# Experts as three float32r products instead of one float32 product, with the bias as a seventh matmul

## The diff under test

Each expert weight is split into a part rounded to float32r and its float32r remainder. GpSimd does it in the first attention batch, for four experts at a time in a buffer that SyncE refills when the split of the four before is counted; the rounded parts go to DRAM, because their later place in SBUF still holds keys and queries, and are loaded back in the last batch. The turned rows are split as well, ScalarE copying the rounded part and VectorE taking the remainder. A tile is then six float32r matmuls (rounded x rounded, remainder x rounded, rounded x remainder, two chunks each), after a matmul of two rows of ones with the two parts of the bias, which SyncE loads for every tile. ScalarE copies the sum out of PSUM. Three tiles are turned ahead in place of two.

```diff
+            def split_weights(e):
+                half, at = e // 2 % 2, e % SPLITS
+                if e == 2:
+                    pool.wait_ge(be_stored, 32)
+                wait(pool, hi_stored[half], 32 * (e // SPLITS))
+                pool.wait_ge(we_loaded, 16 * SPLITS * (e // SPLITS + 1))
+                nc.gpsimd.tensor_copy(split[:, at], raw[:, at]).then_inc(hi_rounded, 1)
+                pool.wait_ge(hi_rounded, e + 1)
+                nc.gpsimd.dma_start(we_hi[e].rearrange("k p d -> p k d"), split[:, at].bitcast(F32)).then_inc(hi_stored[half], 16)
+                nc.gpsimd.tensor_tensor(we_t[:, e], raw[:, at], split[:, at].bitcast(F32),
+                                        ALU.subtract).then_inc(weights_split, 1)
+            for e in range(NX):
+                split_weights(e)
...
+            def load_weights(some):
+                wait(sp, weights_split, SPLITS * some)
+                for at in range(SPLITS):
+                    sp.dma_start(raw[:, at], we[SPLITS * some + at].rearrange("(k p) o -> p k o", p=P)).then_inc(we_loaded, 16)
+            load_weights(0)
...
-                if b == 1:
-                    for e in range(g * NX // NG, (g + 1) * NX // NG):
-                        sp.dma_start(we_t[:, e], we[e].rearrange("(k p) o -> p k o", p=P)).then_inc(we_loaded, 16)
+                if b == 0 and g < 3:
+                    load_weights((1, 2, 4)[g])
...
                     if not (last and g == NG - 1):
                         place_max(NG * b + g + 2, (g + 1) % NG)
+                    if (b, g) == (0, 2):
+                        load_weights(3)
                     if not last:
                         sp.wait_ge(out_done, ST * (NG * b + g + 1))
                         load_stack(sp, b + 1, g)
                         load_bulk(b, g)
...
                     if not (last and g == NG - 1):
                         move_attn(sp, b, g)
+                    if last and g < NG - 1:
+                        load_rounded(g)
...
+            def load_bias(n):
+                ph = phase(n)
+                if n == 0:
+                    sp.wait_ge(be_stored, 32)
+                    sp.wait_ge(keyed_done, 5 * UNITS * NG * B)
+                if n == START[ph]:
+                    sp.wait_ge(expert_ready, ph + 1)
+                wait(sp, made, n - BIASES + 1)
+                e = looked_up(sp, expert_tab, whose, n, (NX - 1, NX - 1))
+                sp.dma_start(biases[:, n % BIASES].bitcast(F32),
+                             be_parts[bass.ds(e, 1)].rearrange("o r d -> (o r) d")).then_inc(bias_loaded[n % BIASES], 16)
...
             for n in range(ROWS_IN):
                 load_rows(n)
+            for n in range(BIASES):
+                load_bias(n)
             for n in range(ALL):
                 store_rows(n)
+                if n + BIASES < ALL:
+                    load_bias(n + BIASES)
                 if n + ROWS_IN < ALL:
                     load_rows(n + ROWS_IN)
...
             def copy_proj(c, t, at):
                 act.wait_ge(proj_done, LT * c + t + 1)
                 wait(act, norm_turned, 2 * (c - 1))
+                if c == 0:
+                    act.wait_ge(weights_split, NX)
...
-                nc.scalar.activation(rows_t[:, n % ROWS_T, :], psum[:, TURNED[n % 2], 0:D], ACT.Copy).then_inc(rows_copied, 1)
+                nc.scalar.activation(rows_hi[:, n % ROWS_T], psum[:, TURNED[n % AHEAD], 0:D], ACT.Copy).then_inc(rows_copied, 1)
+
+            def copy_made(n):
+                act.wait_ge(made, n + 1)
+                wait(act, made_stored[n % ROWS_OUT], 16 * (n // ROWS_OUT))
+                nc.scalar.activation(rows_out[:, n % ROWS_OUT], psum[:, MADE[n % 2], 0:D], ACT.Copy).then_inc(made_copied, 1)
...
-            def add_expert(n):
-                if n == 0:
-                    dve.wait_ge(be_loaded, 16)
-                dve.wait_ge(made, n + 1)
-                wait(dve, made_stored[n % ROWS_OUT], 16 * (n // ROWS_OUT))
-                e = looked_up(dve, expert_tab, taken, n, (NX - 1, NX - 1))
-                nc.vector.tensor_tensor(rows_out[:, n % ROWS_OUT, :].unsqueeze(1), psum[:, MADE[n % 2], 0:D].unsqueeze(1),
-                                        be_rows[:, bass.ds(e, 1), :], ALU.add).then_inc(made_copied, 1)
+            def split_rows(n):
+                dve.wait_ge(rows_copied, n + 1)
+                nc.vector.tensor_tensor(rows_lo[:, n % ROWS_T], psum[:, TURNED[n % AHEAD], 0:D],
+                                        rows_hi[:, n % ROWS_T].bitcast(F32), ALU.subtract).then_inc(rows_split, 1)
...
-                pe.wait_ge(rows_copied, n + 1)
                 wait(pe, made_copied, n - 1)
-                for k in range(KC):
-                    last = nc.tensor.matmul(psum[:, MADE[n % 2], 0:D], rows_t[:, n % ROWS_T, k * P:(k + 1) * P],
-                                            we_t[:, bass.ds(e, 1), k, :], start=(k == 0), stop=(k == KC - 1))
+                pe.wait_ge(bias_loaded[n % BIASES], 16 * (n // BIASES + 1))
+                nc.tensor.matmul(psum[:, MADE[n % 2], 0:D], two_ones[:], biases[:, n % BIASES], start=True, stop=False)
+                pe.wait_ge(rows_split, n + 1)
+                for m, (a, w, k) in enumerate(TERMS):
+                    rows = (rows_lo if a else rows_hi)[:, n % ROWS_T, k * P:(k + 1) * P]
+                    last = nc.tensor.matmul(psum[:, MADE[n % 2], 0:D], rows, (we_t if w else hi_t)[:, bass.ds(e, 1), k, :],
+                                            start=False, stop=(m == len(TERMS) - 1))
```

More of the change, by code:

```diff
@@ L33 @@
 TOP_K = 2
+STACK = HP * (S + L) // D
+SPLITS = 4
 Q_SLABS = (0, 0, 1)
@@ L66, in mixed_kernel @@
         wo_t = kept("wo_t", [P, KC, D], F32)
-        k_stack = kept("k_stack", [P, NG, HP, S], F32R)
+        stacks = kept("stacks", [P, SPLITS * KC + NG * STACK, D], F32R)
+        by_group = stacks[:, SPLITS * KC:].rearrange("p (g n) d -> p g (n d)", g=NG)
+        k_stack = by_group[:, :, 0:HP * S].rearrange("p g (h s) -> p g h s", h=HP)
+        q_stack = by_group[:, :, HP * S:HP * (S + L)].rearrange("p g (h l) -> p g h l", h=HP)
         v_stack = kept("v_stack", [P, NG, ST, GH * VW], F32)
-        q_stack = kept("q_stack", [P, NG, HP, L], F32R)
         stack_loaded = [whole.enter_context(nc.semaphore(f"stack_loaded{g}")) for g in range(NG)]
@@ L209, in _ @@
                 at = u * ROWS + MROW
-                sp.dma_start(k_stack[at:at + 2].rearrange("p g h s -> p (g h s)").rearrange(
-                    "p (n l) -> p n l", l=P).bitcast(F32),
-                    one_row[:].unsqueeze(1).to_broadcast([2, NG * HP * S // P, P])).then_inc(ones_set, 16)
+                for g in range(NG):
+                    sp.dma_start(k_stack[at:at + 2, g].rearrange("p h s -> p (h s)").rearrange(
+                        "p (n l) -> p n l", l=P).bitcast(F32),
+                        one_row[:].unsqueeze(1).to_broadcast([2, HP * S // P, P])).then_inc(ones_set, 16)
             batch(1)
@@ L220, in _ @@
                 batch(b)
-            sp.wait_ge(ones_set, 32)
+            sp.wait_ge(ones_set, 32 * NG)
         @block.gpsimd
@@ L502, in attend_and_feed @@
     PHASE = (0, 0, 0, 1)
-    TURNED, MADE = (0, 1), (2, 7)
-    ROWS_IN, ROWS_T, ROWS_OUT, FETCHED = 8, 3, 4, 8
+    TURNED, MADE = (0, 1, 6), (2, 7)
+    AHEAD = len(TURNED)
+    ROWS_IN, ROWS_T, ROWS_OUT, FETCHED, BIASES = 8, 4, 4, 8, 4
     TURN_ATT = (((0, 1), SINGLE), ((0, 3), SINGLE))
@@ L519, in attend_and_feed @@
     GRIP = 4
-    T_ATT, T_PROJ, T_NORM, T_HIDE, T_SCORE, T_EXP, T_RANK = 3, 4, 9, 11, 14, 15, 21
-    T_COMBINE = START[1] + 7
+    T_ATT, T_PROJ, T_NORM, T_HIDE, T_SCORE, T_EXP, T_RANK = 3, 5, 11, 14, 18, 19, 26
+    T_COMBINE = START[1] + 9
     xs = [nc.dram_tensor(f"xs{i}", [PAST[i] + P, D], F32, kind="Internal").ap() for i in range(2)]
-    be_copy = nc.dram_tensor("be_copy", [NX, D], F32, kind="Internal").ap()
+    we_hi = nc.dram_tensor("we_hi", [NX, KC, P, D], F32, kind="Internal").ap()
+    be_parts = nc.dram_tensor("be_parts", [NX, 2, D], F32, kind="Internal").ap()
     ys = [nc.dram_tensor(f"ys{i}", [TILES[i] * P, D], F32, kind="Internal").ap() for i in range(2)]
@@ L543, in attend_and_feed @@
         attn_out = sb("attn_out", [P, 2, GH, LT, E], F32)
-        we_t = sb("we_t", [P, NX, KC, D], F32)
+        we_t = sb("we_t", [P, NX, KC, D], F32R)
+        two_ones = sb("two_ones", [2, P], F32R)
         total = sb("total", [P, NT, D], F32)
@@ L603, in attend_and_feed @@
         back_at = sb("back_at", [P, B, TOP_K, LT], U32)
-        free = q_stack[:].rearrange("p g h l -> p (g h l)").bitcast(F32).rearrange("p (n d) -> p n d", d=D)
-        rows_in, fetched = free[:, 0:ROWS_IN], free[:, ROWS_IN:ROWS_IN + FETCHED]
+        hi_t = stacks[:, 0:NX * KC].rearrange("p (e k) d -> p e k d", k=KC)
+        split = stacks[:, 0:SPLITS * KC].rearrange("p (e k) d -> p e k d", k=KC)
+        raw = x2_norm[:].rearrange("p a t d -> p (a t) d").rearrange("p (e k) d -> p e k d", k=KC)
+        be_raw = x2_t[0:NX, 0, 0:D]
```

(122 more changed lines are left out.)

55 lines of the change are left out of this document (23 added, 32 removed).

## The program it belongs to

```python
# x (4, 512, 256), ctx (4, 1024, 256), 16 heads, 20 experts of 256 x 256, top 2 of them for every token
qp, kp, vp = (layernorm(x) @ Wq.T + bq), (ctx @ Wq.T + bq), (ctx @ Wq.T + bq)     # split in heads of 16
attn = softmax(scale * einsum("blhe,bshe->bhls", qp, kp))
x = x + einsum("bhls,bshd->blhd", attn, vp).reshape(b, l, 256) @ Wo.T + bo
xf = layernorm(x).reshape(-1, 256)
probs = softmax(gelu(xf @ wg1 + bg1) @ wg2 + bg2)
top_vals, top_idx = top_k(probs, 2)
gates = zeros((N, 20)).at[arange(N)[:, None], top_idx].set(top_vals)
y = sum over e of gates[:, e, None] * (xf @ We[e] + be[e])
x = x + y
```

## Baseline

| what | value |
|---|---|
| time, median of 3 runs | 627.69 us (626.23 to 639.24) |
| profiled execution: time, span | 632.53 us, 630.8 us |
| busy: TensorE, VectorE, ScalarE, GpSimd | 553.5, 445.2, 372.6, 109.5 us |
| 105 to 215 us (most of the opening batch): TensorE, GpSimd busy | 104.75, 5.23 of 110 us |
| 470 to 580 us (end of attention, most of the experts): TensorE, VectorE, ScalarE busy | 103.27, 47.08, 47.28 of 110 us |
| 600 to 631 us (last tiles, fetching back): TensorE, GpSimd busy | 10.41, 16.76 of 31 us |
| granted TensorE clock: mean, 470 to 580, 600 to 631 | 0.934, 0.94, 0.75 of full speed |

### Its profile

One profiled execution on the slowest core, in us unless ns is written; L12 is line 12 of the kernel. 1 busy time (PEld: TensorE's weight loads), 2 busy tenths in 40 slices (PEclk: granted clock), 3 DMA queues, 4 the chain that ended last, 5 costly groups with the idle time before them and its releaser, 6 DMA issues.

```text
span 630.8 us, 9599 instructions
## 1 busy us (share of the span) xinstructions
PE 553.5 (88%) x3106; PEld 282.2 (45%) x3106; DVE 445.2 (71%) x774; ACT 372.6 (59%) x544; POOL 109.5 (17%) x130
## 2 busy tenths in 40 slices
PE   5887767999999999999999999999989989989960
PEld 5666533333333334333343333344333457767750
DVE  3886759888888788875888897888832524753562
ACT  4555452777777777775777777777776534322310
POOL 1000000100000510300001423000253500130764
PEclk9998955899999999996999999999997799999995
DMA  6799995252673482661739665320004344677985
GB/s 200 269 334 299 324 343 100 43 90 78 106 134 56 82 170 57 146 139 48 136 89 240 107 205 136 64 39 9 6 23 138 147 138 146 186 232 217 300 255 181
DMA packets 79394, 94.83 MB, mean 150 GB/s; under 512 B 18660, under 2 KB 62836, under 8 KB 79220
## 3 DMA queue, kind: packets, MB, share of 16 engines
q1 hardware_dynamic: 69364, 79.43, 49.0%
q0 software_dynamic: 3072, 8.39, 4.4%
q10 hardware_dynamic: 6912, 6.42, 3.2%
HBM read 53.71 MB, written 38.03 MB: 145 GB/s over the span
## 4 chain that ended last, share of the span: by engine, by line
PE 53%; ACT 11%; DVE 10%; issue 6%; POOL 3%; DMA 2%; DVEq 1%; ACTq 0%; POOLq 0%
PE psum L1428 14%; PE psum L1418 13%; PE psum L1500 9%; DVE max_part L1057 8%; ACT probs L1004 8%; PE psum L1389 5%; PE psum L1445 3%; PE psum L1486 2%; PE psum L1523 2%; PE psum L1407 2%; PE psum L1395 1%; ACT o_raw L938 1%; POOL x_norm L787 1%; DMA q_stack<-ys,back_at 1%; PE psum L1453 1%
## 5 line engine op out<-in xcount | busy, mean ns | idle before, releaser
L1004 ACT ACTIVATE probs<-psum 128x1024 f32<-128x1024 f32 (+1 forms) x320 | 259.5, 852 | 107.7 <-PE psum L1418 100.9
L1057 DVE TENSOR_REDUCE max_part<-psum 128x2 f32<-128x1024 f32 x242 | 279.9, 1219 | 53.7 <-PE psum L1389 53.5
L1418 PE MATMUL psum<-q_stack,k_stack 50*128 50x512 f32 x512 | 152.3, 488 | 9.2 <-ACT probs L1004 5.4
L1428 PE MATMUL psum<-probs,v_stack 128*17 128x512 f32 x1024 | 141.1, 625 | 0.0
L1389 PE MATMUL psum<-k_stack,q_stack 48*128 48x512 f32 x484 | 113.7, 446 | 17.8 <-PEq L117 7.2
L1418 PEld LDWEIGHTS psum<-q_stack,k_stack 50*128 50x128 f32 x512 | 62.2, 191 | 149.4 <-ACT probs L1004 96.5
L1500 PE MATMUL psum<-we_t,probs 128*128 x280 | 75.4, 392 | 9.7 <-DVE probs L1269 5.5
L1389 PEld LDWEIGHTS psum<-k_stack,q_stack 48*128 48x128 f32 x484 | 60.0, 197 | 50.0 <-DVE max_part L1057 37.2
L979 ACT ACTIVATE probs<-psum 128x256 f32<-128x256 f32 x70 | 26.6, 384 | 66.5 <-PE psum L1486 66.5
L1269 DVE TENSOR_TENSOR probs<-psum,k_stack 128x256 f32<-128x256 f32 x70 | 29.4, 424 | 45.1 <-PE psum L1500 37.0
L1500 PEld LDWEIGHTS psum<-we_t,probs 128*128 128x128 f32 x280 | 47.7, 190 | 20.9 <-issue 16.3
(11 more groups left out here) (140 smaller groups left out, 430.9 us busy)
## 6 DMA issues: line engine op xcount, KB each, us to landing
k_stack<-k_parts SPq DMA_DIRECT2D x96, 128.0 KB, 4.9
q_stack<-xs SPq DMA_DIRECT2D x70, 128.0 KB, 2.6
ys<-probs SPq DMA_DIRECT2D x70, 128.0 KB, 2.7
k_parts<-stage SPq DMA_DIRECT2D x16, 512.0 KB, 9.9
q_stack<-q_parts SPq DMA_DIRECT2D x96, 64.0 KB, 4.0
we_t<-in_L_ffn_We_dram SPq DMA_DIRECT2D x20, 256.0 KB, 6.4
xs<-zeros SPq DMA_DIRECT2D x2, 2560.0 KB, 12.0
v_parts<-v_stage SPq DMA_DIRECT2D x8, 544.0 KB, 10.8
```

The lines of the kernel that those rows point to most:

```text
L1004: nc.scalar.activation(probs[:, uu % 2, at:at + n, :], psum[:, bank:bank + n, :], ACT.Exp, scale=SCALE).then_inc(exp_done, 1)
L1057: nc.vector.tensor_reduce(max_part[:, group % 2, 2 * h:2 * h + 2, t, half:half + 1], psum[:, bank:bank + 2, :], AX_X, ALU.max).then_inc(sc ...
L1418: last = nc.tensor.matmul(psum[:, KEYED + m - at if n == 2 else SINGLE, :], k_stack[rows, g, h, st * P:(st + 1) * P], q_stack[rows, g, h, ...
L1428: last = nc.tensor.matmul(psum[32 * j:32 * j + VW, OUTB, :], v_stack[:, g, st, j * VW:(j + 1) * VW], probs[:, uu % 2, GH * s + j, :], star ...
```

## Measured

The edit cost 8.5% of the run time.

| | before | after |
|---|---|---|
| time, median (all runs) | 629.34 us (626.23 to 639.24) | 681.6 us (681.39 to 682.62) |
| profiled execution: span | 630.8 us | 679.8 us |
| ratio of the times | | 1.085, 95% interval 1.080 to 1.091 |
| ScalarE copies the last attention output (start) | 510.49 us | 525.40 us |
| from there to the end of the span | 120.3 us | 154.4 us |

The account below looks back on a forecast made before the run. The prediction took uninterrupted expert tiles as bound by TensorE before the change, and SyncE as having no room for bias loads. It summed 627.7 + 7 (longer expert stage) + 8 (late row maxima) = 643 us, range 622 to 658.

Parts of the forecast that it names:

- TensorE's tile: Expert tiles: seven float32r matmuls take 0.75 to 0.85 us, so TensorE gains at most 0.1 us a tile, 7 in all.
- SyncE's bias loads: Expert tiles: SyncE has no room for bias loads; a full tile costs about 1.6 us, the stage grows about 7 us.
- The opening batch: First attention batch: SyncE waits for GpSimd's count of 16 splits, so row maxima come 4 to 13 us late, 8 taken.
- The gain on VectorE's side: Expert tiles: VectorE's routing and combining would hold TensorE less, since sums leave through ScalarE; no separate size given.

## Review

### Why the prediction was wrong

The direction was right (643 us, slower, was forecast), the size was not: 681.6 us, 52 us more than before, where 15 were forecast and 658 us was the upper bound.

- **TensorE's tile, the step that failed most.** The forecast had seven float32r products of 0.11 to 0.12 us in 0.75 to 0.85 us, a gain of up to 7 us. The products are as quick as that: six take 0.71 us, and a tile of six products and two transposes takes 0.93 us against 1.08 in float32. But the bias matmul, for which the sum had no cost, is no seventh product. Its stationary operand has two rows where those around it have 128, and neither its weight load nor the one behind it runs ahead: its own starts 0.41 us after the first load of the two transposes, the next 0.31 us after its own, where 128 rows gave 0.22 and 0.11. It adds 0.50 us, and the tile takes 1.43 us. Shown by replacing it, in a kernel that loads only the first four biases (660.8 us, 1.43 us a tile): with a product of 128 rows in its place, the tile came at 1.05 us and the kernel took 647.0 us. Moving TensorE's wait for the split rows ahead of it changed nothing (662.2 us). The Trainium skill, page "TensorE: Matmul & The Clock Gate", section "LDWEIGHTS (loading the stationary operand)", says that a weight load takes its time from its columns, and as long with fewer rows. The trace agrees for the load alone (0.18 us with two rows, 0.19 with 128). What the tile lost lies between the loads: in the change's trace loads of 128x64 and 64x128 also started 0.41 us behind the transposes, and a 128x128 load of another tensor 0.21.
- **SyncE's bias loads: right cause, size off.** The forecast said that SyncE has no room for a third transfer per tile and gave 1.6 us a tile and 7 us in all. It measured 1.73 us a tile, and with the loads of the first four tiles alone the kernel took 660.8 us, 20.8 less, its tiles 107.1 us from first to last store in place of 127.6. The term set SyncE's list against the old stage and left out what a late bias does: TensorE stands until it has landed (12 us in all), and behind such a wait a tile took 2.55 us in place of 1.43, at a granted clock of 0.51; over the stage the clock was 0.90, and 0.98 without the loads.
- **The opening batch: right mechanism, size off.** The forecast was that SyncE, which refills the buffer of raw weights only when GpSimd has counted 16 split ones, places the row maxima of attention late, by 4 to 13 us, with 8 taken. GpSimd's 2.87 us a weight lay inside the estimate of 2.5 to 3.5. But the count came at 205.2 us and not between 193 and 201, since the refill before it was held in the same way, until 188.0 us, and the maxima stand behind the refill and four other transfers: placed at 209.8 us, 13.4 us of waiting. Without the split the kernel took 661.4 us, 20.2 less.
- **The gain on VectorE's side** (sums leaving through ScalarE) does not show in the time. TensorE's 5.5 us of waiting for VectorE in the tiles are gone, but from first to last store the stage grew from 97.6 to 127.6 us, by TensorE's own tile and SyncE's list.

The main cause of the loss is thus the bias as a seventh matmul: its loads and the matmul together are 39.4 us (642.2 us without both), of which the loads are 20.8 and the two-row matmul 18.6; the split in the opening batch is 20.2. They add up to 59.6 us, more than the 52 lost, and the six products' shorter tile (0.93 against 1.08 us; the stage took 91.9 us without the bias where it took 97.6 before the change) would be of the size of the rest. No run took out bias and split together, so that sum is argued and not shown.

### What to carry to other kernels

Count a small matmul in a stream of large ones by what it does to the loads around it: the bias of two rows cost 0.50 us where a full product cost 0.12, so in such a stream a bias is better added in the copy out of PSUM, as before the change, or in a matmul of the same shape. Where a queue already issues as fast as the tiles come (1.04 against 1.08 us), one more transfer per tile sets a new pace (here 1.73 us), and here it brought waits and a lower clock with it. A wait put into the list of the engine that issues everything holds all behind it, and a second one before it has cleared adds to the first.

### What the runs showed that was not expected

- A matmul with a 2x128 stationary operand between 128x128 ones: 0.31 us from its weight load to the next and 0.41 from the two transposes' to it, where 128 rows gave 0.11 and 0.22. Loads of 128x64 and 64x128 behind the same transposes started at 0.41 us too.
- Where TensorE had stood for a bias, the same tile took 2.55 us in place of 1.43, a factor of 1.8, with a granted clock of 0.51 in place of 1.00.
- Where SyncE reads two tables into registers in the same tile, each fourth one, its cycle goes from 1.45 to 2.55 us.
